# Split weights in a two-layer convolution block: low parts written over the weight ring, contiguous 2 MB transfers, and splitting in units of 2048 columns

**Trace summary.** The page is one execution under the profiler, slowest core; times in us unless marked ns, Lnnn a source line. Parts: engine busy times, 40 slices in busy tenths (PEclk is TensorE's granted clock), DMA queues, the critical chain, the costliest instruction groups (busy, mean ns, idle before and its releaser), DMA issues.

```text
span 1766.7 us, 23926 instructions
## 1 busy us (share of the span) xinstructions
PE 1676.5 (95%) x7286; PEld 1309.2 (74%) x7286; DVE 1521.1 (86%) x1580; ACT 1241.7 (70%) x1384; POOL 18.8 (1%) x26
## 2 busy tenths in 40 slices
PE   2999999999999999999989999999999998999988
PEld 2777777777777777777757777777777776777676
DVE  7888888888888888888798999998999987998673
ACT  4877777777777777777657777777777767777521
POOL 0000000000000000000000000000000000000021
PEclk9999999999999999999999999999999998999889
DMA  5999999999999999999859999999999999999600
GB/s 187 347 320 322 322 315 317 326 316 315 322 322 317 316 326 313 320 323 313 300 200 344 349 359 352 354 360 350 353 348 364 346 321 355 348 347 348 244 1 24
DMA packets 222724, 544.51 MB, mean 308 GB/s; under 512 B 8370, under 2 KB 8499, under 8 KB 206004
## 3 DMA queue, kind: packets, MB, share of 16 engines
q1 hardware_dynamic: 222420, 543.02, 89.0%
q10 hardware_dynamic: 288, 1.28, 0.2%
HBM read 543.22 MB, written 1.05 MB: 308 GB/s over the span
## 4 chain that ended last, share of the span: by engine, by line
PE 57%; DMA 19%; DVE 12%; issue 7%; ACT 5%; DVEq 0%; POOL 0%; SPq 0%; ACTq 0%; POOLq 0%
PE bank L908 15%; PE bank L910 15%; PE bank L909 15%; DMA ring<-in_L_conv_Wo 11%; DVE w_lo L652 8%; DMA ring<-in_L_conv_Wv 6%; ACT w_hi L367 4%; PE bank L938 2%; PE bank L927 2%; PE bank L933 2%; PE bank L943 2%; PE bank L944 2%; PE bank L1075 1%; DVE prod_re L763 1%; DVE prod_im L659 1%
## 5 line engine op out<-in xcount | busy, mean ns | idle before, releaser
L652 DVE TENSOR_TENSOR w_lo<-ring,w_hi 128x1024 fp32r<-128x1024 f32 x1024 | 1213.4, 1220 | 170.1 <-ACT w_hi L367 166.9
L367 ACT ACTIVATE w_hi<-ring 128x1024 fp32r<-128x1024 f32 x1024 | 1050.6, 1054 | 383.1 <-PE bank L910 202.7
L908 PE MATMUL bank<-w_hi,x_hi 128*128 128x512 f32 x1536 | 648.6, 422 | 19.8 <-DVE w_lo L652 19.6
L910 PE MATMUL bank<-w_hi,x_lo 128*128 128x512 f32 x1536 | 602.5, 392 | 0.0
L909 PE MATMUL bank<-w_lo,x_hi 128*128 128x512 f32 x1536 | 601.7, 392 | 0.0
L908 PEld LDWEIGHTS bank<-w_hi,x_hi 128*128 128x128 f32 x1536 | 290.1, 189 | 107.5 <-DVE w_lo L652 42.1
L909 PEld LDWEIGHTS bank<-w_lo,x_hi 128*128 128x128 f32 x1536 | 290.4, 189 | 78.8 <-issue 23.0
L910 PEld LDWEIGHTS bank<-w_hi,x_lo 128*128 128x128 f32 x1536 | 289.6, 189 | 62.8
L908 PE MATMUL bank<-w_hi,o_hi 128*128 128x512 f32 x512 | 213.6, 417 | 20.2 <-DVE w_lo L652 19.4
L909 PE MATMUL bank<-w_lo,o_hi 128*128 128x512 f32 x512 | 202.3, 395 | 0.0
L910 PE MATMUL bank<-w_hi,o_lo 128*128 128x512 f32 x512 | 201.9, 394 | 0.0
(11 more groups left out here) (139 smaller groups left out, 754.7 us busy)
## 6 DMA issues: line engine op xcount, KB each, us to landing
ring<-in_L_conv_Wq SPq DMA_DIRECT2D x128, 1024.0 KB, 5.8
ring<-in_L_conv_Wk SPq DMA_DIRECT2D x128, 1024.0 KB, 5.6
ring<-in_L_conv_Wv SPq DMA_DIRECT2D x128, 1024.0 KB, 7.2
ring<-in_L_conv_Wo SPq DMA_DIRECT2D x128, 1024.0 KB, 7.4
store<-in_L_conv_kernel SPq DMA_DIRECT2D x1, 2048.0 KB, 18.5
store<-in_end_const SPq DMA_DIRECT2D x1, 1556.0 KB
store<-in_x SPq DMA_DIRECT2D x2, 512.0 KB, 7.2
store<-in_L_conv_bo ACTq DMA_DIRECT2D x1, 1024.0 KB, 9.2
```

The lines of the kernel that those rows point to most:

```text
L367: s_.activation(w_hi[:, u % SPLITS, :], ring[:, slot, bass.ts(u % 2, SUB * 512)], ACT.Copy).then_inc(hi_done, 1)
L652: v.tensor_tensor(w_lo[:, u % SPLITS, :], ring[:, u // 2, bass.ts(u % 2, SUB * 512)], w_hi[:, u % SPLITS, :].bitcast(f32), ALU.subtract).t ...
L908: t_.matmul(acc, a_hi, hi, start=start, stop=False)
L910: last = t_.matmul(acc, a_lo, hi, start=False, stop=stop)
```

**Starting point.**

- time, median of 3 runs: 1767.79 us (1765.96 to 1768.41)
- the profiled execution's own time, its span: 1768.51 us, 1766.7 us
- busy over the span: PE, DVE, ACT: 1676.5 us (95%), 1521.1 us (86%), 1241.7 us (70%)
- mean granted TensorE clock: 0.985 of full speed
- `w_lo` on VectorE, 128 x 1024: 1024 times, mean 1220 ns
- `w_hi` on ScalarE, 128 x 1024: 1024 times, mean 1054 ns
- bias add on VectorE, 128 x 512: mean 683 ns
- read from HBM, mean rate: 543.22 MB, 308 GB/s
- chain that ended last: PE 57%, DMA 19%, DVE 12%, issue 7%, ACT 5%

**Task.**

```python
xn = _ln(x, ln1_scale, ln1_bias)
q = _proj_heads(xn, Wq, bq)          # 128 tokens x 2048  @  2048 x 16384
k = _proj_heads(xn, Wk, bk)
v = _proj_heads(xn, Wv, bv)
out = jnp.fft.irfft2(jnp.fft.rfft2(_x_to_patch(q)) * jnp.fft.rfft2(_x_to_patch(k)), s=(P, P))
o = v * _ln(_patch_to_x(out), ln2_scale, ln2_bias)
y = _patch_conv(o, Wo, bo)           # 128 tokens x 16384  @  16384 x 2048
...
x = x + _L0_conv_ref(_gn(x), ...)
x = x + _L1_conv_ref(_gn(x), ...)    # 16 x 16 low modes, pointwise conv, gelu
```

**Modification.** The low part is written over the weight itself, in a ring of eight slots of 1 MB, so a slot is free when TensorE has used it and not when VectorE has split it. `w_hi` has four places of 2048 columns. ScalarE and VectorE split in units of 2048 columns (two subs), four units a tile; what stood between the subs in their orders now stands between units. TensorE waits for a unit at every second sub, and its own order is unchanged. The host lays the weights out so that a transfer of 2 MB, half a tile, reads rows of 16 KB and fills two slots.

```diff
-SLOTS, PIECE = 4, 4
-SPLITS, SUB = 8, 2
+PIECE, UNITS = 4, 4
+UNIT = PIECE * 512
+SLOTS, HI_SLOTS = 8, 4
+SUB = 2
...
-        w_hi, w_lo = (nc.alloc_sbuf_tensor_at(n, [128, SPLITS, SUB * 512], f32r, offset=arena_at + i * 4 * split_size)
+        ring = arena[:, 0:ring_size].rearrange("p (s n) -> p s n", s=SLOTS)
+        w_lo = nc.alloc_sbuf_tensor_at("w_lo", [128, SLOTS, UNIT], f32r, offset=arena_at)
+        w_hi = nc.alloc_sbuf_tensor_at("w_hi", [128, HI_SLOTS, UNIT], f32r, offset=arena_at + 4 * ring_size)
...
-            def load(tile, g, src):
-                need(sp, lo_done, subs_before(tile) + 2 * g - 2 * SLOTS + 2)
-                sp.dma_start(ring[:, g, :], src).then_inc(arrived[g], 16)
+            def load(tile, h, src):
+                need(sp, mm_done, subs_before(tile) + 4 * h - 2 * SLOTS + 4)
+                pair = UNITS // 2 * tile[1] + h
+                sp.dma_start(ring[:, 2 * pair:2 * pair + 2, :], src.rearrange("p (s n) -> p s n", s=2)
+                             ).then_inc(arrived[pair], 16)
...
-            def split(tile, u):                                    # ScalarE
-                m = subs_before(tile) + u
-                need(act, mm_done, m - SPLITS + 1)
-                s_.activation(w_hi[:, u % SPLITS, :], ring[:, slot, bass.ts(u % 2, SUB * 512)],
-                              ACT.Copy).then_inc(hi_done, 1)
+            def high(tile, g):
+                slot = UNITS * odd + g
+                need(act, mm_done, subs_before(tile) + 2 * g - 2 * HI_SLOTS + 2)
+                s_.activation(w_hi[:, g, :], ring[:, slot, :], ACT.Copy).then_inc(hi_done, 1)
...
-            def split(tile, u):                                    # VectorE
-                dve.wait_ge(hi_done, m + 1)
-                v.tensor_tensor(w_lo[:, u % SPLITS, :], ring[:, u // 2, bass.ts(u % 2, SUB * 512)], ...
+            def low(tile, g):
+                slot = UNITS * tile[1] + g
+                dve.wait_ge(hi_done, units_before(tile) + g + 1)
+                v.tensor_tensor(w_lo[:, slot, :], ring[:, slot, :], w_hi[:, g, :].bitcast(f32), ALU.subtract
+                                ).then_inc(lo_done, 1)
...
             def qk(d, before):                                     # VectorE
-                for u in range(SUBS):
-                    split((d, 0), u)
-                    if u == 2 and before:
+                for g in range(UNITS):
+                    low((d, 0), g)
+                    if g == 1 and before:
                         q_col(d - 1)
...
-                for u in range(SUBS):
-                    split((d, 1), u)
-                    if u == 2 and before:
+                for g in range(UNITS):
+                    low((d, 1), g)
+                    if g == 1 and before:
                         k_col(d - 1)
-                    if u == 5 and before:
+                    if g == 2 and before:
                         product_re(d - 1)
-                    if u == 6 and before:
                         product_im(d - 1)
...
             def o_part(d):                                         # VectorE
-                for u in range(SUBS):
-                    split(o_tile(d - 1), u)
-                    if u == 2:
+                for g in range(UNITS):
+                    low(o_tile(d - 1), g)
+                    if g == 1:
                         norm(d)
-                    if u == 6:
+                    if g == 2:
                         times_v(d)
...
             def blocks(tile, u, places):                           # TensorE
-                m = subs_before(tile) + u
-                pe.wait_ge(lo_done, m + 1)
+                g = u // 2
+                if u % 2 == 0:
+                    pe.wait_ge(lo_done, units_before(tile) + g + 1)
...
+    for n in ("L0_conv_Wq", "L0_conv_Wk", "L0_conv_Wv"):           # host
+        w = arrays[n].reshape(2, 2 * PIECE, 128, DIM, M)
+        arrays[n] = np.ascontiguousarray(w.transpose(3, 0, 2, 1, 4)).reshape(DIM, 2, 128, 2 * PIECE * M)
+    w = arrays["L0_conv_Wo"].reshape(PIX, 2, CH // 2, HP, DIM, FEAT)
+    arrays["L0_conv_Wo"] = np.ascontiguousarray(w.transpose(4, 1, 0, 3, 2, 5)).reshape(DIM, 2, 128, 2 * FEAT)
```

More of the change, by code:

```diff
@@ L136, in program @@
         arena_at = -(-nc.sbuf_base // 32) * 32
-        split_size = SPLITS * SUB * 512
-        arena = sb("arena", [128, 2 * split_size])
-        w_hi, w_lo = (nc.alloc_sbuf_tensor_at(n, [128, SPLITS, SUB * 512], f32r, offset=arena_at + i * 4 * split_size)
-                      for i, n in enumerate(("w_hi", "w_lo")))
+        ring_size = SLOTS * UNIT
+        arena = sb("arena", [128, ring_size + HI_SLOTS * UNIT])
+        ring = arena[:, 0:ring_size].rearrange("p (s n) -> p s n", s=SLOTS)
+        w_lo = nc.alloc_sbuf_tensor_at("w_lo", [128, SLOTS, UNIT], f32r, offset=arena_at)
+        w_hi = nc.alloc_sbuf_tensor_at("w_hi", [128, HI_SLOTS, UNIT], f32r, offset=arena_at + 4 * ring_size)
         q_swap_at = -(-nc.sbuf_base // 32) * 32
@@ L143, in program @@
         store = sb("store", [128, DIM * M])
-        ring = sb("ring", [128, SLOTS, PIECE * 512])
         x_hi = sb("x_hi", [128, KC, TOK], f32r)
@@ L167, in program @@
         Y0 = 4
-        flat = ring[:, :, :].rearrange("p a b -> p (a b)")
+        flat = arena[:, ring_size:ring_size + HI_SLOTS * UNIT]
         d_of = lambda d: store[:, bass.ts(d, M)]
@@ L213, in scratch @@
             place[0] += n
-            assert place[0] <= 2 * split_size
+            assert place[0] <= ring_size
             return arena[:, place[0] - n:place[0]]
@@ L233, in program @@
         gelu_sb = [sum_y, sum_sq]
-        arrived = [sem(f"arrived{i}") for i in range(SLOTS)]
+        arrived = [sem(f"arrived{i}") for i in range(SLOTS // 2)]
         x_in = [sem(f"x_in{i}") for i in range(2)]
@@ L279, in program @@
         subs_before = lambda tile: 2 * SUBS * tile[0] + SUBS * tile[1]
+        units_before = lambda tile: 2 * UNITS * tile[0] + UNITS * tile[1]
         TOTAL_SUBS = subs_before((2 * DIM, 0))
@@ L283, in _, with tile_rows @@
         def _(sp):
[L284 to L289, removed]
-            def load(tile, g, src):
-                need(sp, lo_done, subs_before(tile) + 2 * g - 2 * SLOTS + 2)
-                sp.dma_start(ring[:, g, :], src).then_inc(arrived[g], 16)
[L296 to L302, removed]
+            def load(tile, h, src):
[3 more added lines that the diff above has]
+                             ).then_inc(arrived[pair], 16)
+            def tile_rows(tile, w, d):
+                for h in range(2):
+                    load(tile, h, w[d, h])
             def qk(d):
-                in_rows((d, 0), wq, d)
-                in_rows((d, 1), wk, d)
+                tile_rows((d, 0), Wq, d)
+                tile_rows((d, 1), Wk, d)
             for h in range(2):
@@ L314, in _ @@
                 qk(d)
-            in_rows(V_FIRST, wv, 0)
+            tile_rows(V_FIRST, Wv, 0)
             with sp.Fori(1, K_AT) as d:
-                in_rows(v_tile(d), wv, d)
-                out_rows(o_tile(d - 1), d - 1)
+                tile_rows(v_tile(d), Wv, d)
+                tile_rows(o_tile(d - 1), Wo, d - 1)
             sp.wait_ge(ln_centred, 2 * MAC // M)
@@ L329, in _ @@
             sp.dma_start(ones, conv_b[:, SP16 * C:]).then_inc(end_in, 16)
-            out_rows(O_LAST, DIM - 1)
+            tile_rows(O_LAST, Wo, DIM - 1)
             for g in range(SG):
@@ L358, in _ @@
             act.dma_start(bo_row, bo.partition_broadcast(128)).then_inc(bo_in, 16)
-            def split(tile, u):
+            def high(tile, g):
                 r, odd = tile
-                m = subs_before(tile) + u
-                slot = u // 2
-                if u % 2 == 0:
-                    act.wait_ge(arrived[slot], 16 * (2 * r + odd + 1))
-                need(act, mm_done, m - SPLITS + 1)
-                s_.activation(w_hi[:, u % SPLITS, :], ring[:, slot, bass.ts(u % 2, SUB * 512)],
-                              ACT.Copy).then_inc(hi_done, 1)
+                slot = UNITS * odd + g
+                if g % 2 == 0:
+                    act.wait_ge(arrived[slot // 2], 16 * (r + 1))
+                need(act, mm_done, subs_before(tile) + 2 * g - 2 * HI_SLOTS + 2)
+                s_.activation(w_hi[:, g, :], ring[:, slot, :], ACT.Copy).then_inc(hi_done, 1)
             def deviations(var_step, done):
@@ L380, in _ @@
             last.then_inc(gn_ready, 1)
-            for u in range(2):
-                split((0, 0), u)
+            high((0, 0), 0)
             for g in range(4):
@@ L385, in _ @@
                 s_.activation(sq[:, 512 * g:512 * g + 512], xn[:, 512 * g:512 * g + 512], ACT.Square).then_inc(xn_squared, 1)
-            for u in range(2, 4):
-                split((0, 0), u)
+            high((0, 0), 1)
             act.wait_ge(dve_step, LN_VAR)
@@ L435, in qk @@
             def qk(d, before):
-                for u in range(SUBS):
-                    if before or u >= 4:
-                        split((d, 0), u)
```

(141 more changed lines are left out.)

**Predicted.** The prediction took TensorE to bound Q/K fully and V/O for 195.4 of 200 us, with late bias adds and products with v making it idle. Sum: 1768 + 155 (Q/K) + 45 (V/O, net) = 1968 us, range 1915 to 2010.

**After the run.** The kernel now needs 15.8% more time.

The changed kernel takes 2048.11 us (median of 4 runs, 2042.06 to 2054.77) where the kernel before takes 1768.1 us: a ratio of 1.158, 95% interval 1.155 to 1.162. It is slower, and by some 80 us more than forecast. The profiled execution took 2042.06 us, its span is 2040.3 us, 273.6 us above that of before.

The account below looks back on a forecast made before the run.

Parts of the forecast that it names:

- the direction: Whole kernel: the change makes it slower, 1968 us from 1768, with a chance of 0.91.
- TensorE bounds Q/K and faster transfers give nothing there: Q/K stage: TensorE is busy all the time, so faster transfers gain nothing.
- the idle time in Q/K: Q and K tiles: spectrum waits for the late bias add, TensorE idle 2.5 us a tile, 62 tiles, 155 us.
- the idle time in V/O: O tiles: product with v ahead of the last unit, about 2.7 us idle a pair, net 40 to 60 us.
- weights no longer come late: V/O stage: 4.6 of 200 us lost to late weights is regained, some 0.55 us a pair of about 23.7.
- The clock was left at 1.00: Whole kernel: the prediction named no clock change, and its sum of idle times held no term for one.
- the strongest way to a faster kernel: Bias add and product with v in time: Q/K unchanged, V/O some 22.5 us a pair, 1730 us; faster had chance 0.05.

**Why the direction and the idle time were right and the time was not.**

**The main cause.** The change made the kernel 280 us slower because two kinds of small VectorE steps, behind which TensorE waits, came to stand behind units of twice the size: the bias adds of Q and K columns, and the product with v in an O tile. The bias adds stood behind a split of 1024 columns (a sub) and now stand behind one of 2048, whose place TensorE frees one sub (1.36 us) later and which takes 1.92 us on ScalarE and 2.29 us on VectorE in place of 1.06 and 1.23. TensorE takes the transform of these columns (the spectrum) two subs, 2.7 us, after that place comes free, and the chain takes 4.9 us: TensorE idles 2.2 us in every Q and K tile. The product with v waits for the turn of v and now stands ahead of the last unit of the O tile, for which TensorE waits 2.44 us. With the bias adds one unit earlier, and units, ring and 2 MB transfers kept, the kernel took 1831 us in place of 2048, which is 217 of the 280 us; with the product with v moved behind the last unit as well it took 1723 us, 2.6% faster than before the change (ratio 0.974, interval 0.971 to 0.977). The kernel of before, with only its bias adds moved two splits later, took 1907 us.

**Right: TensorE bounds Q/K and faster transfers give nothing there.** In the Q/K stage the weights came at 319 GB/s before, and they do so again with the orders put right, at the same 26.28 us for a pair of a Q and a K tile; only the DMA's busy share fell from 0.96 to 0.88. The Trainium skill, Perfetto Trace Analysis, DMA Optimizations, says that larger transfers use HBM's bandwidth better. The lower share at the same rate agrees, but where TensorE sets the pace it is worth no time.

**Right: the idle time in Q/K.** The forecast worked out from rows of before that the spectrum would wait 2.5 us a tile, 155 us in all, with estimates of 2.0 us for ScalarE and 2.3 us for VectorE. A pair at full clock took 31.17 us where it took 26.28: 4.89 us a pair, 2.44 us a tile, and over 31 pairs 152 us. That wait shows as 2.20 us, since the profile has each matmul last 0.39 us though the next starts 0.23 us after it: from start to start the gap is 2.60 us (422.65 to 425.25 us in the trace) in place of 0.23, and the first matmuls behind it come some 0.1 us later still. VectorE's 2288 ns for 2048 columns and 1220 ns for 1024 also bear out the Trainium skill, VectorE: DVE Perf Modes, section on the TRN2 errata, whose formula of (N + 151) cycles at 0.96 GHz gives 2291 and 1224 ns.

**Right in gross, a little too high in net: the idle time in V/O.** Forecast were about 2.7 us of idle time an O tile; 2.44 us of waiting show, and a pair of a V and an O tile took 24.97 us at full clock where it took 22.28 with the product with v moved, which is 2.69. Against it the forecast set 0.55 us a pair that weights no longer come late, and netted 1.3 to 2 us, 40 to 60 us in all. That relief was larger: a pair took 23.73 us before (mean of 29 pairs, one of 34.1 us left out), 1.45 above 22.28. The net is 1.24 us x 31 = 38 us.

**Wrong: the clock was left at 1.00.** This is the step that failed. The forecast summed idle times and ran every matmul at the clock of the undisturbed stage. But behind many of the new gaps the granted clock fell to 0.50, that is to 1.2 GHz, for some 3 us of work (472 to 476 us in the trace), and matmuls then started 0.43 us apart in place of 0.23. The Trainium skill, TensorE: Matmul & The Clock Gate, section "HAM oscillation — how this bites in real kernels", puts the cost of a throttled stretch at half its length. The trace agrees: at 0.43 in place of 0.23 us a matmul, a little under half of such a stretch is lost, and pairs with one such stretch are 1.6 us longer.

Over the Q/K stage the mean pair is 33.01 us, 1.8 us above the pair at full clock: 56 us in 31 pairs. In V/O 17 of 30 pairs took 26.6 us in place of 25.0: 27 us. Together 83 us that no term of the sum held. The mean clock of the whole run says much the same: 0.944 of 2040 us after and 0.985 of 1767 us before leave 88 us more lost to it. With idle time gone from Q/K, the clock there went back to 1.00.

152 + 38 + 56 + 27 = 273 us, beside 273.6 us between the two profiled spans. The one long V/O pair and the parts ahead of, between and behind the stages differ by a few us each way, and these differences cancel.

The kernel before held a hint: in its last 127 us, where TensorE was busy for only 108, the granted clock was 0.88.

**Borne out: what the forecast gave as the strongest way to a faster kernel.** It said that with the bias adds and the product with v in time, Q/K would stay as it was, V/O would run at some 22.5 us a pair, and the kernel would take 1730 us. That kernel was built by moving the steps: 22.28 us a pair and 1723 us. The change with its steps in time thus gives about 46 us, nearly all of it in V/O, where the weights no longer come late (376 GB/s where it was 356; in 400 us of that stage ScalarE waits 0.8 us for transfers where it waited 95.7). How much of that comes from the larger rows and how much from the slots was not tried. Nor was the kernel of before run with its product with v at the end of the tile; there VectorE's wait for the turn of v was 3.1 of 400 us, so its place can have cost little.

**What to carry to other kernels.**

When a unit of work is made larger, look at every small step of another kind that is queued behind it on an in-order engine: take the moment at which the place comes free, add the new durations of the chain, and compare with the moment at which the next engine wants the result. A unit twice as large can be cheaper on each engine that splits it and cost 16% overall, and moving three lines in the order gives it all back. When a forecast puts gaps into a stage that kept TensorE busy, price the clock too: here it came to some 45% of the idle time's own net cost (83 beside 190 us).

**What the runs showed of the hardware.**

With idle gaps of 2.20 us in front of each spectrum, about one every 16 us, the mean granted clock of the Q/K stage was 0.94; with gaps of 1.66 and 2.03 us at a like pace it was 0.99, and without gaps 1.00. The same gap was followed by full clock at 425 to 440 us and by half clock at 472 to 476 us in one run; why the one and not the other was not settled.
